# Filler products in TensorE's waits, and linear attention on row tiles of 32 rows

### What does this kernel compute?

```python
x = x + xattn(layernorm(x), ctx)        # softmax over 4,096 keys
x = x + attn(layernorm(x), key, value)  # one key
x = x + ffn(layernorm(x))               # base + the adapter of the smallest reconstruction loss, of 8
x = x + xattn(layernorm(x), ctx)
x = x + linear_attn(layernorm(x))
x = x + moe(layernorm(x))               # 8 experts and a shared one
...
# linear attention, per head
phi_q = elu(q) + 1; phi_k = elu(k) + 1
A = einsum('bhncd,bhnsd->bhncs', phi_q, phi_k)   # lower triangle kept
y = (A @ v + phi_q @ S_prev) / (A.sum(-1) + phi_q @ Z_prev + EPS)
```

### What does the change do?

A filler is a bf16 product of 128 by 128 with 512 columns of ones, into a PSUM bank that nothing reads at that time. Fillers stand ahead of the waits: eleven in each of five `turn` calls, 22 at the start, and one to three (in one place four) at other places, 126 in all. In linear attention two masks over all queries replace sixteen, each product takes only the 32 rows that hold its head and the next one, and the products of four heads go to four PSUM banks. VectorE multiplies only the two diagonal blocks by the triangle, in two instructions per four heads, and ScalarE copies the block between them. The last multiply by the inverse denominators puts the heads back in order and has four instructions instead of two (not shown). Heads are taken in the order of `quad_head` in `gather` too.

```diff
-CAUSAL = 2 * (T + P)
+CAUSAL = T + P
+TILES = P // QUAD
...
+        warm_in = sb("warm_in", [P, BANK], BF16)
+        half_mask = sb("half_mask", [P, 2])
...
-        q_alone = arena[:, 2048:4096].rearrange("p (b h n) -> p b h n", b=4, h=2)
-        causal = arena[:, 4096:4096 + 4 * CAUSAL].rearrange("p (b n) -> p b n", b=4)
+        q_half = arena[:, 2048:3072].rearrange("p (e c n) -> p e c n", e=2, c=DC)
+        causal = arena[:, 4096:4096 + 2 * TILES * CAUSAL].rearrange("p (b r n) -> p b r n", b=2, r=TILES)
-        tri = w_kv[:, 0:CAUSAL]
+        tri = w_kv[:, 0:P]
+        def quad_head(s, r):
+            return HP * (s // 2) + 2 * r + s % 2
...
         @block.gpsimd
+            nc.gpsimd.memset(warm_in[:], 1.0).then_inc(warm_set, 1)
...
         @block.scalar, linear()
-                def mask_pair(p):
-                    if p >= 4:
-                        act.wait_ge(cause_ps, p - 3)
-                    for i in range(2):
-                        h = 2 * p + i
-                        nc.scalar.activation(q_alone[:, p % 4, i, :], phi_q[:, h // HP, :], ACT.Copy,
-                                             scale=head_mask[:, h % HP:h % HP + 1]).then_inc(q_masked, 1)
+                def mask_half(e):
+                    nc.scalar.activation(q_half[:, e, :, :], phi_q, ACT.Copy,
+                                         scale=half_mask[:, e:e + 1]).then_inc(q_masked, 1)
+                def copy_later_queries(s):
+                    act.wait_ge(cause_ps, s + 1)
+                    if s >= 2:
+                        act.wait_ge(lin_ps, s - 1)
+                    for n in (1, 0):
+                        if n == 0:
+                            act.wait_ge(cause_sb, 2 * s + 1)
+                        r = 2 * n
+                        nc.scalar.copy(causal[:, s % 2, r:r + 2, P:T], psum[:, r:r + 2, P:T]).then_inc(cause_rest, 1)
...
-                for p in range(2, PAIRS):
-                    mask_pair(p)
-                    if p == PAIRS - 3:
-                        copy_sums(0)
-                for m in range(1, MQ):
-                    copy_sums(m)
+                copy_later_queries(0)
+                for s in range(1, MQ):
+                    copy_later_queries(s)
+                    copy_sums(s - 1)
+                copy_sums(MQ - 1)
...
         @block.vector, linear()
-                for p in range(PAIRS):
-                    dve.wait_ge(cause_ps, p + 1)
-                    if p >= 4:
-                        dve.wait_ge(lin_ps, (p - 4) // 2 + 1)
-                    b = 2 * (p % 2)
-                    nc.vector.tensor_tensor(causal[:, p % 4, :], psum[:, b:b + 2, :].rearrange("p b n -> p (b n)")[:, 0:CAUSAL],
-                                            tri, ALU.mult).then_inc(cause_sb, 1)
+                for s in range(MQ):
+                    dve.wait_ge(cause_ps, s + 1)
+                    if s >= 2:
+                        dve.wait_ge(lin_ps, s - 1)
+                    for n in range(2):
+                        if n == 1:
+                            dve.wait_ge(cause_rest, 2 * s + 1)
+                        r = 2 * n
+                        def diagonal(w):
+                            return w.rearrange("p r (k n) -> p r k n", n=P)[:, :, 0:3:2, :]
+                        nc.vector.tensor_tensor(diagonal(causal[:, s % 2, r:r + 2, :]), diagonal(psum[:, r:r + 2, 0:CAUSAL]),
+                                                tri.unsqueeze(1).unsqueeze(1).to_broadcast([P, 2, 2, P]),
+                                                ALU.mult).then_inc(cause_sb, 1)
...
         @block.tensor
+            def keep_warm(n, b):
+                for _ in range(n):
+                    mm(bank(b), warm_in[:, 0:P], warm_in[:])
...
             def turn(n):
+                if n > 1:
+                    keep_warm(11, 2)
                 for t in range(TT):
                     pe.wait_ge(y_ready, TT * (n - 1) + t + 1)
...
+            pe.wait_ge(warm_set, 1)
+            keep_warm(22, 2)
             pe.wait_ge(consts, 3)
             turn_chunk(0, 0)
+            keep_warm(1, 2)
             turn(1)
...
             def attention(layer):
                     maxima(layer, 0, 0, k)
                     if layer == 0 and 1 <= k <= 5:
                         turn_weight(k - 1)
+                        keep_warm(2, 7)
...
+                    if k >= NMAX - 2 and layer:
+                        keep_warm(3, 7)
                 if layer:
                     pe.wait_ge(q_stacked, PAIRS)
+                else:
+                    pe.wait_ge(raw_sb, 5)
+                    pe.wait_ge(vo_sb, 1)
                 maxima(layer, 0, 1, 0)
+                keep_warm(2, 7)
...
                 shift(layer, 0, 0)
+                keep_warm(2, 1)
...
+                keep_warm(2, 1)
                 total(H * layer + H - 1)
+                keep_warm(1, 1)
                 pe.wait_ge(head_done, H * (layer + 1))
...
                 last.then_inc(at_ps, 1)
+                keep_warm(2, 1)
                 pe.wait_ge(at_sb, layer + 1)
...
             def adapters():
+                keep_warm(2, 2)
                 pe.wait_ge(rec_loss, NE)
                 mm(bank(7, NE), ones[:], loss[:]).then_inc(loss_ps, 1)
+                keep_warm(3, 2)
                 pe.wait_ge(picked, 1)
                 nc.tensor.transpose(psum[0:NE, 7, P:2 * P], pick[:, 1, :], ident[:]).then_inc(pick_ps, 1)
+                keep_warm(3, 2)
                 pe.wait_ge(ada_sb, M0)
...
             def linear():
-                def products(p):
-                    b, c = 2 * (p % 2), 2 * p // HP
-                    pe.wait_ge(q_masked, 2 * (p + 1))
-                    if p >= 2:
-                        pe.wait_ge(cause_sb, p - 1)
-                    mm(bank(b), phi_k[:, c, 0:P], q_alone[:, p % 4, :, :].rearrange("p h n -> p (h n)"))
-                    mm(bank(b + 1, T).rearrange("p (h n) -> p h n", h=2), phi_k[:, c, P:T],
-                       q_alone[:, p % 4, :, P:T]).then_inc(cause_ps, 1)
+                def products(s):
+                    c, e = s // 2, s % 2
+                    pe.wait_ge(q_masked, e + 1)
+                    for n in range(2):
+                        if s >= 1:
+                            pe.wait_ge(cause_sb, 2 * (s - 1) + n + 1)
+                            pe.wait_ge(cause_rest, 2 * s - n)
+                        for r in (2 * n, 2 * n + 1):
+                            rows = slice(QUAD * r, QUAD * (r + 1))
+                            mm(bank(r, T), phi_k[rows, c, 0:P], q_half[rows, e, c, :])
+                    for r in range(TILES):
+                        rows = slice(QUAD * r, QUAD * (r + 1))
+                        last = mm(psum[:, r, T:CAUSAL], phi_k[rows, c, P:T], q_half[rows, e, c, P:T])
+                    last.then_inc(cause_ps, 1)
...
                 products(0)
                 for m in range(MQ):
-                    products(2 * m + 1)
+                    if m < MQ - 1:
+                        products(m + 1)
                     if m >= 1:
                         turn_heads(m - 1)
-                    if m < MQ - 1:
-                        products(2 * m + 2)
                     gather(m)
                 turn_heads(MQ - 1)
+                keep_warm(4, 2)
                 pe.wait_ge(lin_out, TT)
...
                 last.then_inc(at_ps, 1)
+                keep_warm(2, 2)
                 pe.wait_ge(at_sb, LAYERS + 1)
                 project(w_lp, (0, 1), aT)
```

More of the change, by code:

```diff
@@ L250, in perceiver @@
         const_set = sem("const_set")
+        warm_set = sem("warm_set")
         consts = sem("consts")
@@ L334, in perceiver @@
         cause_sb = sem("cause_sb")
+        cause_rest = sem("cause_rest")
         lin_ps = sem("lin_ps")
@@ L641, in _ @@
             pool.wait_ge(tri_set, 2)
-            for c in (0, T, 2 * T, 2 * T + P):
-                nc.gpsimd.affine_select(out=tri[:, c:c + P], in_=tri[:, c:c + P], compare_op=ALU.is_ge, fill=0.0,
-                                        base=0, pattern=[[1, P]], channel_multiplier=-1).then_inc(tri_set, 1)
+            nc.gpsimd.affine_select(out=tri, in_=tri, compare_op=ALU.is_ge, fill=0.0,
+                                    base=0, pattern=[[1, P]], channel_multiplier=-1).then_inc(tri_set, 1)
             pool.wait_ge(in_e[0], 16 * PIECES)
@@ L796, in copy_sums @@
                     nc.scalar.copy(lin_o[:, m % 2, :], bank(6, T)).then_inc(lin_sb, 1)
-                act.wait_ge(mask_set, 1)
+                act.wait_ge(mask_set, 2)
                 act.wait_ge(phi_sb, 1)
-                mask_pair(0)
-                mask_pair(1)
+                mask_half(0)
+                mask_half(1)
                 act.wait_ge(lv_ps, 1)
@@ L1031, in _ @@
                                     ALU.add).then_inc(mask_set, 1)
+            dve.wait_ge(mask_set, 1)
+            nc.vector.tensor_reduce(half_mask[:], head_mask[:].rearrange("p (r e) -> p e r", e=2), AX.X,
+                                    ALU.add).then_inc(mask_set, 1)
```

(35 more changed lines are left out.)

### Where does the old version spend its time?

The page is one execution under the profiler, slowest core; times in us unless marked ns, Lnnn a source line. Parts: engine busy times, 40 slices in busy tenths (PEclk is TensorE's granted clock), DMA queues, the critical chain, the costliest instruction groups (busy, mean ns, idle before and its releaser), DMA issues.

```text
span 726.0 us, 14461 instructions
## 1 busy us (share of the span) xinstructions
PE 665.8 (92%) x5281; PEld 371.9 (51%) x5281; DVE 530.3 (73%) x836; ACT 423.7 (58%) x776; POOL 66.8 (9%) x85
## 2 busy tenths in 40 slices
PE   5999996899999999986877999999999969589997
PEld 4888873343333333334653343333333345479997
DVE  5767677888888888613557988888888335587874
ACT  3535443577777777751323777777777824336663
POOL 3212131000000000000000000000000042120000
PEclk9999999999999999996988999999999989799999
DMA  6368999656565654298011474757570020024440
GB/s 210 120 222 187 228 312 151 95 81 99 78 101 75 103 73 60 68 254 165 1 43 30 60 110 67 108 75 104 74 106 5 1 88 1 0 88 140 157 138 15
DMA packets 52583, 74.31 MB, mean 102 GB/s; under 512 B 15422, under 2 KB 41670, under 8 KB 49542
## 3 DMA queue, kind: packets, MB, share of 16 engines
q1 hardware_dynamic: 51948, 72.53, 48.6%
q10 hardware_dynamic: 576, 0.98, 0.9%
HBM read 59.67 MB, written 13.24 MB: 100 GB/s over the span
## 4 chain that ended last, share of the span: by engine, by line
PE 84%; DVE 8%; DMA 3%; ACT 3%; issue 1%; ACTq 1%; SPq 0%; DVEq 0%
PE psum L1346 81%; DMA f_w<-k_parts 2%; DVE mx L1051 2%; PE psum L1365 1%; ACT pbuf L732 1%; DVE pbuf L1178 1%; PE psum L1397 1%; DMA k_parts<-arena 1%; DMA arena<-in_ctx 1%; DVE route L1258 1%; DVE x L1135 0%; ACTq L889 0%; DVE stats L924 0%; ACTq L884 0%; DVE y L953 0%
## 5 line engine op out<-in xcount | busy, mean ns | idle before, releaser
L732 ACT ACTIVATE pbuf<-psum 128x512 f32<-128x512 f32 x512 | 277.9, 595 | 109.3 <-PE psum L1346 108.5
L1051 DVE TENSOR_REDUCE mx<-psum 128x1 f32<-128x1024 f32 x256 | 306.3, 1222 | 37.8 <-PE psum L1346 35.6
L1346 PE MATMUL psum<-qst,arena 98*128 98x256 bf16 x1024 | 161.3, 278 | 4.2 <-DVE qst L1077 3.0
L1346 PE MATMUL psum<-pbuf,vst 128*17 128x256 f32 x2048 | 164.2, 388 | 0.3
L1346 PEld LDWEIGHTS psum<-qst,arena 98*128 98x128 bf16 x1024 | 68.8, 97 | 134.0 <-ACT pbuf L732 98.3
L1346 PE MATMUL psum<-arena,qst 64*128 64x512 bf16 (+1 forms) x272 | 103.1, 392 | 7.9 <-DVE mx L1051 2.8
L1346 PE MATMUL psum<-f_w,w_kv 64*128 64x512 bf16 x240 | 93.8, 394 | 0.0
L1346 PEld LDWEIGHTS psum<-pbuf,vst 128*17 128x17 f32 x2048 | 36.2, 95 | 47.9 <-issue 42.5
L612 POOL COPY vst<-values 128x512 f32<-128x512 f32 (+1 forms) x32 | 19.6, 615 | 433.9 <-PE psum L1346 433.9
L1346 PEld LDWEIGHTS psum<-arena,qst 64*128 64x128 bf16 (+1 forms) x272 | 24.8, 93 | 61.6 <-issue 54.8
L702 ACT ACTIVATE arena<-psum,zero_col 128x512 bf16<-128x512 f32 x16 | 11.0, 688 | 35.2 <-PE psum L1346 35.2
(11 more groups left out here) (199 smaller groups left out, 938.6 us busy)
## 6 DMA issues: line engine op xcount, KB each, us to landing
arena<-k_parts SPq DMA_DIRECT2D x186, 128.0 KB, 5.0
k_parts<-arena SPq DMA_DIRECT2D x16, 768.0 KB, 4.1
f_w<-k_parts SPq DMA_DIRECT2D x108, 64.0 KB, 5.4
arena<-in_ctx SPq DMA_DIRECT2D x8, 512.0 KB, 5.4
expert_raw<-in_L_ffn_gate_w SPq DMA_DIRECT2D x4, 512.0 KB, 3.9
expert_raw<-in_L_ffn_up_w SPq DMA_DIRECT2D x4, 512.0 KB, 4.8
expert_raw<-in_L_ffn_down_w SPq DMA_DIRECT2D x4, 512.0 KB, 5.9
pbuf<-in_L_ffn_gate_w SPq DMA_DIRECT2D x4, 512.0 KB, 3.9
```

The lines of the kernel that those rows point to most:

```text
L732: nc.scalar.activation(pbuf[:, g % NBUF, n % 2 * BANK:(n % 2 + 1) * BANK], bank(n % 2), ACT.Exp, scale=SCALE).then_inc(probs, 1)
L1051: nc.vector.tensor_reduce(mx[:, u % 2, n:n + 1], psum[:, b:b + 2, :].rearrange("p b n -> p (b n)"), AX.X, ALU.max).then_inc(max_part, 1)
L1346: return nc.tensor.matmul(o, lhsT, rhs, start=start, stop=stop, **k)
```

### What were the times without the change?

| | before |
|---|---|
| median of 3 runs | 728.48 us (726.01 to 730.84) |
| the profiled execution's own time | 727.74 us |
| its span | 726.0 us |
| TensorE busy | 665.8 us, 92% |
| VectorE busy | 530.3 us, 73% |
| ScalarE busy | 423.7 us, 58% |
| TensorE's granted clock, mean | 0.96 of full |
| the chain of waits | PE 84%, DVE 8%, DMA 3%, ACT 3% |
| mean of a bf16 product of 512 columns in the attention loops | 0.392 to 0.394 us |

### Did it help?

The kernel now needs 2.4% less time.

| | before | after |
|---|---|---|
| median beside it | 729.66 us (4 runs) | 713.04 us (4 runs) |
| the profiled execution's own time | 727.74 us | 714.04 us |
| its span | 726.0 us | 712.3 us |
| TensorE busy | 665.8 us, 92% | 674.7 us, 95% |
| TensorE's granted clock, mean | 0.96 | 0.983 |

The change makes the kernel faster: 0.9758 of the time before, 95% interval 0.9723 to 0.9793. Timed again later with six runs, it gave 0.9725 (0.9682 to 0.9768). The ratio is not quite that of the two medians: here it says 17.7 us, and the medians lie 16.6 us apart.

What follows compares the result with a forecast made beforehand. TensorE was taken to bound the kernel (busy 92% of the span, 84% of the chain of waits). 15 - 2 + 4.5 = 17.5 us less than 728.5 gives 711 us, 702 to 721 in 8 of 10 cases.

Steps and rivals of the forecast that it cites:

- 15 us from the clock: Between the attention loops: fillers in TensorE's waits hold its clock, winning back three quarters of 20 us, 15 us.
- 2 us back for fillers that outlast their waits: At TensorE's waits: eleven fillers take 2.3 us at full clock and fit; 2 us allowed for overruns.
- 4.5 us from the row tiles: Linear attention: four row tiles side by side shorten four heads from 3.77 to about 2.6 us; four rounds save 4.5 us.
- the shortage of the opening of the first attention: First of four windows between attention loops: clock short of full by 3.4 us, counted in the 28.9 us together.
- two or three dips: Opening of both attentions: VectorE's maxima are nearly as long as the products, so two or three clock dips stay.
- The round: Linear attention, four heads from gather to gather: about 2.6 us with masks, hand-overs and new products, against 3.77 before.
- the masks bind: Linear attention: with shorter products, two VectorE mask products of 512 elements at 0.7 us each set the round.
- The strongest way to the other side: Fillers at 4.3 us outlast every wait, some dips stay, row tiles run one after another: 736 us; slower given 0.03.

### Why was the prediction right, and which of its terms were off?

The prediction was 711 us, 17.5 us less than before: 15 us from the clock, 2 us back for fillers that outlast their waits, 4.5 us from the row tiles. Measured were 713.0 us beside 729.7, ratio 0.9758 (0.9723 to 0.9793), 16.6 us between the medians and 17.7 by the ratio. The mechanism held, but part of the closeness is luck: the clock's gain was put too high and the overruns too high, and the two errors cancel.

**The main cause.** The fillers keep TensorE at 2.4 GHz behind most of its waits, and the waits are long enough to hold them. With the fillers alone, linear attention as before, the kernel took 717.15 us beside 730.65, by the ratio 12.6 us less (8 to 17). That is the larger part of the gain; the products of linear attention, 4.2 us shorter, are most of the rest. With the same fillers cut to 16 columns, and the row tiles in, it took 729.66 us, ratio 0.9997: products of 512 columns in the wait do it, and instructions of 16 columns at the same place don't. The mean clock went from 0.96 to 0.983, and eight products behind the fourth normalisation from 3.78 to 1.99 us. It does not work each time. Before, the first products behind all five waits for normalised rows ran at the low clock; in the five traces with eleven fillers in each of these waits, 20 of 25 such places were at full clock. By the page "TensorE: Matmul & The Clock Gate" of the Trainium skill, section "What's actually happening", the array's default state is throttled and activity releases the throttle; the run with short fillers agrees: its mean clock is 0.953, and 0.951 without any.

**The clock's 15 us, less 2 us for overruns: 13 us.** The fillers alone gave 12.6 us, so the net is near, inside a wide interval. Its parts were not as the prediction had them:

- It counted the shortage of the opening of the first attention, 3.4 us, like the others. Without the 37 fillers there and at the start the ratio was 0.974 (0.9689 to 0.9791), with them 0.9725 (0.9682 to 0.9768): they bought nothing that can be measured. Why is open. In one trace of the changed kernel the clock is full to 134 us, and TensorE then waits 3.1 us for keys instead of 2.1 and goes on at 135.41 us instead of 135.51, at the low clock behind that wait. In a second trace of the same kernel that wait is missing, and the clock is low in the opening in spite of the fillers (0.69 from 126 to 132 us).
- It said that two or three dips would stay. Six places have a low clock after the change, two of them new. Of the 29 us by which the clock was short of full over the span, 12 us were left, so 0.58 of it went, where three quarters of the time lost to the clock were to come back.
- The waits held their fillers: eleven take 2.54 us where 2.3 were assumed, and 3.20 in one place at a partly low clock; the wait for the rows still ends last in all five places, with 5.0 us left of 17.6, and in none of them do the rows' transposes come later for the fillers. The 2 us for overruns were too much.

**The row tiles' 4.5 us.** From the first product to the end of the last gather the stage takes 11.8 us instead of 16.0, 4.2 us less. The reason given was that the products of 128 rows fill the round and that four tiles run side by side. The groups of TensorE over that stretch show it, before and after (busy us, mean ns, idle before):

```profile
L1346 PE MATMUL psum<-arena 128*128 128x512 f32 (+1 forms) x32 | 11.9, 500 | 0.7 <-ACT arena L789 0.7
L1346 PE MATMUL psum<-arena,w_kv 128*17 128x256 f32 (+1 forms) x64 | 3.4, 329 | 0.8 <-DVE arena L1217 0.8
```

```profile
L1378 PE MATMUL psum<-arena 32*128 32x256 f32 (+1 forms) x64 | 4.9, 408 | 2.1 <-ACT arena L807 1.4 <-ACT arena L794 0.6
L1378 PE MATMUL psum<-arena,w_kv 128*17 128x256 f32 (+1 forms) x64 | 4.0, 376 | 0.0
```

Twice as many products take 4.9 us instead of 11.9, a part of them at the low clock; four heads at full clock take 1.05 us where they took 3.0, 2.9 times less, and not the four times that were assumed (0.75 us). Both kernels stream the same 1,536 columns for four heads, so the tiles do run side by side. The page "TensorE: Matmul & The Clock Gate" of the Trainium skill, section "Measured speedup vs the span model", has 3.07 times for four row tiles with 512 columns, and the 2.9 of this trace are close to it. The round was forecast at 2.6 us and bound by the masks. From gather to gather it took 3.1, 2.3 and 1.7 us, 2.4 in the mean, so the size is near. That the masks bind was right only in part: in the chain of waits over this stage (594 to 609 us) TensorE's products and transposes are over 60%, VectorE's multiply by the triangle 9%. The timeline of after:

```profile
598.22 1.48 PE L1378 MATMUL psum<-arena,w_kv 128*17 128x256 f32 x16
...
601.31 0.84 PE L1378 MATMUL psum<-arena,w_kv 128*17 128x256 f32 x16
...
603.64 0.85 PE L1378 MATMUL psum<-arena,w_kv 128*17 128x256 f32 x16
...
605.35 0.84 PE L1378 MATMUL psum<-arena,w_kv 128*17 128x256 f32 x16
```

**The step that was missing.** The two parts were added as if they did not touch. With the row tiles alone the kernel took 728.24 us beside 730.65, ratio 0.9965 (0.9933 to 0.9997), by the ratio 2.6 us (0.2 to 4.9). The products do take 4.3 us less, but TensorE is idle for 2.0 us among them instead of 0.8, the clock in that stage is 0.85 instead of 1.00, and the stretch behind it takes 22.5 us instead of 21.8, so 0.7 us come back. With the fillers in, that stretch is as long with the row tiles (20.0 us) as without (19.9 us), so there nothing is lost. In the changed kernel the clock of the stage is low as well, 0.86. It need not be: in the kernel without the opening fillers, with the same row tiles, it was 1.00 and the stage took 11.0 us. What the two parts give apart is 12.6 and 2.6 us, together 17.7 and 20.1 us in two timings, all with intervals of several us, so the times don't tell whether they add up or help each other.

**The strongest way to the other side** had fillers of 0.39 us that outlast every wait, and row tiles one after another. Neither occurred: 0.39 us is the modelled length of a product that overlaps its neighbour, eleven take 2.54 us, 0.23 us each, and the tiles do overlap.

### What carries over to other kernels?

Where TensorE waits a few microseconds for a short serial chain on another engine, products of 512 columns into an unused bank cost nothing as long as they end before the wait does, and mostly keep its clock at 2.4 GHz for the work behind the wait; as many of 16 columns did nothing. Put them where TensorE's own work follows on the path: eight products behind one such wait went from 3.78 to 1.99 us, and 37 fillers at the start and in the opening of an attention, where TensorE waits for loads and for VectorE in turn, bought nothing that could be measured. A change that makes TensorE's work shorter in a stage full of hand-overs can lower the clock there and behind it (here 0.7 us of 4.3 came back), so look at the granted clock behind each such change. And take the stages that a change does not touch as a measure of chance: here the first attention ended between 319.1 and 323.2 us, and the last stage took 86.1 or about 87.6 us, from one trace to the next.

### What did the runs show of the hardware that was not expected?

- The granted clock of the first microseconds isn't to be trusted. In the profile it is 1.00 from the start, but 22 fillers there take 7.47 us, 0.34 us each, against 0.23 us later; and in the kernel before, eight transposes at 7.5 us take 1.94 us, after the change 1.06 us. The products themselves show the level.
- The clock can fall although fillers stood in the wait before. In the changed kernel, after the fillers at 581.85 us, 2.54 us long, and a remaining wait of 1.11 us, the eight products of linear attention's queries took 3.68 us, as long as the 3.78 without any; after fillers at 361.83 us with a remaining wait of 1.00 us they took 1.99 us. And when the same changed kernel was profiled again, the first place took 1.99 us too, with the same fillers and the same 1.11 us of wait. So one and the same program keeps or loses its clock at a place from one execution to the next; what decides it isn't settled. First the changed kernel, then the same kernel profiled again:

```profile
585.50 0.76 PE L1436 MATMUL psum<-ident,y 128*128 128x128 f32 x4 [1.11 <-DVE y L969]
586.72 3.68 PE L1378 MATMUL psum<-hT,w_lq 128*128 128x256 f32 x8 [0.46 <-ACT hT L676]
```

```profile
584.40 0.76 PE L1436 MATMUL psum<-ident,y 128*128 128x128 f32 x4 [1.11 <-DVE y L969]
585.63 1.99 PE L1378 MATMUL psum<-hT,w_lq 128*128 128x256 f32 x8 [0.46 <-ACT hT L676]
```

- The last stage is about 1.5 us longer when it begins at the low clock. In the kernel with the fillers and the old linear attention its first 2.3 us have a clock of 0.58 and it takes 87.6 us; in both traces of the change it begins at 1.00 and takes 86.1 us, as in the kernel before.
